# Sums of A and its transpose for batch 0 on TensorE, and new instruction sequences

## The diff under test

For batch 0 alone, `a_transposes` makes the sum of SIG and its transpose in the bank by five accumulating matmuls, and `add_a(0, ...)` is gone from GpSimd's sequence. `w_ready` of batch 0 is now raised by `lnx`. Beside it, the sequences of the DMA queue and of all four compute engines are written anew. The core of the diff, with the beginnings of the sequences up to where batch 2 begins; in the part left out, helpers are interleaved anew likewise:

```diff
+    PE_SUMS = (0,)
 ...
-            w_load(0, w_gate, 0); w_load(0, w_gate, 1); w_load(0, w_gate, 2); c_load(0, 1, 2); c_load(1, 2, 4)
-            w_load(0, w_gate, 3); x_load(0); x_load(1); w_load(1, w_up, 0); w_load(1, w_up, 1); w_load(1, w_up, 2)
-            x_load(2); w_load(1, w_up, 3); w_transpose(0, 0); w_transpose(0, 1); w_transpose(0, 2)
-            w_load(2, w_down, 0); w_load(2, w_down, 1); w_load(2, w_down, 2); w_load(2, w_down, 3)
-...
+            w_load(0, w_gate, 0); w_load(0, w_gate, 1); x_load(0); c_load(0, 1, 2); w_load(0, w_gate, 2)
+            w_load(0, w_gate, 3); w_load(1, w_up, 0); w_load(1, w_up, 1); w_load(1, w_up, 2); w_load(1, w_up, 3)
+            w_load(2, w_down, 0); w_transpose(0, 0); c_load(1, 2, 4); w_transpose(0, 1); x_load(1); x_load(2)
+            w_load(2, w_down, 1); w_load(2, w_down, 2); w_load(2, w_down, 3); w_transpose(0, 2); w_transpose(0, 3)
+            xq(0, 0); w_transpose(1, 0); w_transpose(1, 1); w_transpose(1, 2); w_transpose(1, 3); xq(0, 1)
+            xq(0, 2); xq(0, 3); w_transpose(2, 0); x_load(3); w_transpose(2, 1); w_transpose(2, 2)
+...
+                    if a in PE_SUMS:
+                        nc.tensor.matmul(at_bank(a, j)[:, :], identf[:, :], SIG[:, j, :], start=True, stop=False)
+                        for s in range(NT):
+                            last = nc.tensor.matmul(at_bank(a, j)[:, s * P:(s + 1) * P], SIG[:, s, j * P:(j + 1) * P],
+                                                    identf[:, :], start=False, stop=(s == NT - 1))
+                        last.then_inc(aT_psum, 1)
+                        continue
 ...
-            warm(8, 1); gate(0); up(0); miss_total(1); sims(2, 1); w_total(2); sims(2, 2); gate(1); sims(2, 3)
-            a_transposes(1, 0); a_transposes(1, 1); up(1); gate(2); up(2); gate(3); up(3); a_transposes(1, 2)
-            a_transposes(1, 3); gate(4); up(4); gate(5); pre(3); up(5); gate(6); up(6); down(0, 0); down(0, 1)
-...
+            warm(8, 1); gate(0); up(0); miss_total(1); sims(2, 1); w_total(2); gate(1); sims(2, 2); sims(2, 3)
+            a_transposes(1, 0); up(1); a_transposes(1, 1); a_transposes(1, 2); gate(2); up(2); gate(3)
+            a_transposes(1, 3); up(3); gate(4); gate(5); up(4); pre(3); gate(6); up(5); gate(7); up(6); pre_g(3)
+...
-            counts(0, 0, 0); counts(0, 0, 1); counts(0, 1, 0); counts(0, 1, 1); counts(0, 2, 0); evac_GT(1)
-            counts(0, 2, 1); sims(1, 0); counts(0, 3, 0); counts(0, 3, 1); tanhs(0, 0); tanhs(0, 1); sims(1, 1)
-            w_abs(1, 0); w_abs(1, 1); sims(1, 2); sims(1, 3); tanhs(0, 2); w_abs(1, 2); tanhs(0, 3); w_abs(1, 3)
-            counts(1, 0, 0); counts(1, 0, 1); counts(1, 1, 0); w_round(1, 0); counts(1, 1, 1); counts(1, 2, 0)
-            w_round(1, 1); w_round(1, 2); counts(1, 2, 1); counts(1, 3, 0); centre(0, 0); x_squares(0, 0)
-            centre(0, 1); x_squares(0, 1); centre(0, 2); x_squares(0, 2); centre(0, 3); x_squares(0, 3)
-            evac_hT(2); counts(1, 3, 1); tanhs(1, 0); tanhs(1, 1); tanhs(1, 2); evac_GT(2); w_abs(2, 3)
-            w_abs(2, 0); w_round(1, 3); w_abs(2, 1); sims(2, 0); w_abs(2, 2); sims(2, 1); tanhs(1, 3); silu(0)
-...
+            counts(0, 0, 0); counts(0, 0, 1); counts(0, 1, 0); counts(0, 1, 1); counts(0, 2, 0); counts(0, 2, 1)
+            evac_GT(1); counts(0, 3, 0); w_abs(1, 0); sims(1, 0); counts(0, 3, 1); w_abs(1, 1); w_abs(1, 2)
+            w_abs(1, 3); sims(1, 1); sims(1, 2); sims(1, 3); tanhs(0, 0); tanhs(0, 1); w_round(1, 0); tanhs(0, 2)
+            tanhs(0, 3); w_round(1, 1); w_round(1, 2); counts(1, 0, 0); counts(1, 0, 1); counts(1, 1, 0)
+            counts(1, 1, 1); w_round(1, 3); counts(1, 2, 0); centre(0, 0); counts(1, 2, 1); x_squares(0, 0)
+            counts(1, 3, 0); centre(0, 1); x_squares(0, 1); centre(0, 2); x_squares(0, 2); centre(0, 3)
+            evac_hT(2); counts(1, 3, 1); tanhs(1, 0); x_squares(0, 3); evac_GT(2); tanhs(1, 1); w_abs(2, 3)
+            w_abs(2, 0); w_abs(2, 1); w_abs(2, 2); sims(2, 0); silu(0); tanhs(1, 2); tanhs(1, 3); sims(2, 1)
+...
-            w_abs(0, 0); sim_stats(0, 0, 1); sim_stats(0, 2, 3); w_abs(0, 2); w_abs(0, 3); x_stats(0, 0, 1)
-            w_scale(0); w_quant(0, 0); w_quant(0, 1); w_quant(0, 2); x_stats(0, 2, 3); rank(0, 0); rank(0, 1)
-            rank(0, 2); rank(0, 3); sim_stats(1, 0, 1); sim_stats(1, 2, 3); note_misses(0); threshold(0)
-            general_path(0); w_scale(1); masked(0, 0); masked(0, 1); masked(0, 2); masked(0, 3); x_stats(1, 0, 1)
-            x_stats(1, 2, 3); w_quant(0, 3); w_quant(1, 0); w_quant(1, 1); x1(0, 0); x1(0, 1); w_quant(1, 2)
-            x1(0, 2); x1(0, 3); x_absmax(0, 0); x_scale(0, 0); x_absmax(0, 1); x_scale(0, 1); x_absmax(0, 2)
-            x_scale(0, 2); x_absmax(0, 3); rank(1, 0); x_scale(0, 3); x_cast(0, 0); rank(1, 1); rank(1, 2)
-...
+            w_abs(0, 0); sim_stats(0, 0, 1); sim_stats(0, 2, 3); x_stats(0, 0, 1); w_abs(0, 2); w_abs(0, 3)
+            x_stats(0, 2, 3); w_scale(0); w_quant(0, 0); w_quant(0, 1); rank(0, 0); rank(0, 1); rank(0, 2)
+            rank(0, 3); w_scale(1); sim_stats(1, 0, 1); w_quant(0, 2); sim_stats(1, 2, 3); note_misses(0)
+            threshold(0); general_path(0); masked(0, 0); masked(0, 1); masked(0, 2); masked(0, 3)
+            x_stats(1, 0, 1); x_stats(1, 2, 3); w_quant(0, 3); x1(0, 0); w_quant(1, 0); w_quant(1, 1)
+            w_quant(1, 2); w_quant(1, 3); x1(0, 1); x1(0, 2); x1(0, 3); x_absmax(0, 0); x_scale(0, 0)
+            x_absmax(0, 1); x_scale(0, 1); x_absmax(0, 2); x_scale(0, 2); x_absmax(0, 3); x_scale(0, 3)
+...
-                    G_.tensor_scalar(X[:, a, j, :], X[:, a, j, :], lnc[:, 1, j:j + 1], lnc[:, 2, j:j + 1],
-                                     ALU.mult, ALU.add)
+                    last = G_.tensor_scalar(X[:, a, j, :], X[:, a, j, :], lnc[:, 1, j:j + 1], lnc[:, 2, j:j + 1],
+                                            ALU.mult, ALU.add)
+                    if a in PE_SUMS:
+                        last.then_inc(w_ready, 1)
 ...
-            sigmoids(0, 3); first_threshold(1, 0); first_threshold(1, 1); update(1, 0, 0); update(1, 0, 1)
-            update(1, 1, 0); add_a(0, 0); add_a(0, 1); update(1, 1, 1); update(1, 2, 0); add_a(0, 2); add_a(0, 3)
-            update(1, 2, 1); ln_coef(1); update(1, 3, 0); x_round(0, 0); update(1, 3, 1); x_round(0, 1); lnx(1, 0)
-            lnx(1, 1); lnx(1, 2); lnx(1, 3); x_round(0, 2); x_round(0, 3); x_coef(0); sigmoids(1, 0)
-...
+            first_threshold(1, 0); sigmoids(0, 3); first_threshold(1, 1); update(1, 0, 0); update(1, 0, 1)
+            update(1, 1, 0); update(1, 1, 1); update(1, 2, 0); update(1, 2, 1); ln_coef(1); update(1, 3, 0)
+            x_round(0, 0); x_round(0, 1); update(1, 3, 1); x_round(0, 2); x_round(0, 3); lnx(1, 0); lnx(1, 1)
+...
```

More of the change, by code:

```diff
@@ L296, in _ @@
[L296 to L300, removed]
@@ L301, in _ @@
-            xq(3, 1); hT_rows(10); store(5); store(6); xq(3, 2); hT_rows(11); xq(3, 3); hT_rows(12); store(7)
-            hT_rows(13); hT_rows(14); store(8); store(9); store(10); hT_last(0); hT_last(1); store(11); store(12)
-            store(13); store(14); store(15)
+            w_load(0, w_gate, 0); w_load(0, w_gate, 1); x_load(0); c_load(0, 1, 2); w_load(0, w_gate, 2)
+            w_load(0, w_gate, 3); w_load(1, w_up, 0); w_load(1, w_up, 1); w_load(1, w_up, 2); w_load(1, w_up, 3)
+            w_load(2, w_down, 0); w_transpose(0, 0); c_load(1, 2, 4); w_transpose(0, 1); x_load(1); x_load(2)
@@ new lines, in _ @@
+            w_load(2, w_down, 1); w_load(2, w_down, 2); w_load(2, w_down, 3); w_transpose(0, 2); w_transpose(0, 3)
+            xq(0, 0); w_transpose(1, 0); w_transpose(1, 1); w_transpose(1, 2); w_transpose(1, 3); xq(0, 1)
+            xq(0, 2); xq(0, 3); w_transpose(2, 0); x_load(3); w_transpose(2, 1); w_transpose(2, 2)
+            w_transpose(2, 3); xq(1, 0); xq(1, 1); hT_rows(0); hT_rows(1); xq(1, 2); xq(1, 3); hT_rows(2)
+            hT_rows(3); hT_rows(4); store(0); store(1); store(2); xq(2, 0); xq(2, 1); hT_rows(5); xq(2, 2)
@@ L304, in _ @@
+            hT_rows(6); hT_rows(7); xq(2, 3); store(3); store(4); store(5); hT_rows(8); hT_rows(9); xq(3, 0)
+            xq(3, 1); xq(3, 2); store(6); xq(3, 3); hT_rows(10); hT_rows(11); hT_rows(12); store(7); store(8)
+            hT_rows(13); hT_rows(14); hT_last(0); hT_last(1); store(9); store(10); store(11); store(12); store(13)
+            store(14); store(15)
             sp.wait_ge(s_out, 16 * TILES)
@@ L438, in _ @@
             a_transposes(0, 1); a_transposes(0, 2); a_transposes(0, 3); pre(2); pre_g(2); warm(8, 0); sims(2, 0)
-            warm(8, 1); gate(0); up(0); miss_total(1); sims(2, 1); w_total(2); sims(2, 2); gate(1); sims(2, 3)
-            a_transposes(1, 0); a_transposes(1, 1); up(1); gate(2); up(2); gate(3); up(3); a_transposes(1, 2)
-            a_transposes(1, 3); gate(4); up(4); gate(5); pre(3); up(5); gate(6); up(6); down(0, 0); down(0, 1)
```

(120 more changed lines are left out.)

7 lines of the change are left out of this document (added).

## The program it belongs to

```python
# attention-like mixing, once per batch
sim = einsum('bhnd,bhmd->bnm', Q, K) / (sqrt(d) * H)      # h = ctx_512, 4 heads
threshold = top_k(sim, 153)[0][..., -1:]                  # per row
A = sigmoid(sim) * (sim >= threshold)
A = (A + swapaxes(A, -1, -2)) * 0.5
x = x + (1 - gamma) * layernorm(x) + gamma * A
# feed-forward: activations quantized to 8 bits per row, weights to -1, 0, 1
y = layernorm(x)
x = x + bitlinear(silu(bitlinear(y, w_gate)) * bitlinear(y, w_up), w_down)
```

## The kernel as it stood

| what | value |
|---|---|
| time, median of 3 (lowest to highest) | 272.76 us (272.71 to 273.06) |
| the profiled execution's own time | 272.7 us |
| its span | 269.8 us |
| busy PE, VectorE, ScalarE, GpSimd | 215.5, 215.6, 192.0, 171.2 us |
| PE busy from 0 to 75 us of the span | mostly under seven tenths of a slice |
| PE busy from 130 us to 250 us | nine tenths or more of each slice |
| mean granted TensorE clock | 0.911 |
| granted TensorE clock from 20 to 60 us | 0.59 |
| chain of waits, 47.6 to 107.7 us | runs through ScalarE, one helper behind the other |
| ScalarE busy from 60 to 80 us | 20.00 of 20 us |

### Profiler output for the unedited kernel

How to read it: one execution, slowest core, us unless ns; L and a number is a source line. 1 busy time by engine, 2 the same in 40 slices (tenths; PEclk the granted TensorE clock), 3 DMA queues, 4 the chain that set the end, 5 groups by cost and what they waited for, 6 DMA issues and landing times.

```text
span 269.8 us, 3680 instructions
## 1 busy us (share of the span) xinstructions
PE 215.5 (80%) x947; PEld 105.0 (39%) x958; DVE 215.6 (80%) x379; ACT 192.0 (71%) x325; POOL 171.2 (63%) x324
## 2 busy tenths in 40 slices
...
DMA packets 78998, 39.18 MB, mean 145 GB/s; under 512 B 67968, under 2 KB 70272, under 8 KB 78464
## 3 DMA queue, kind: packets, MB, share of 16 engines
...
...
## 4 chain that ended last, share of the span: by engine, by line
PE 31%; ACT 20%; issue 15%; DVE 15%; POOLq 6%; POOL 6%; DMA 4%; DVEq 3%; ACTq 0%
PE U L394 10%; PE DN L413 10%; PE G L380 9%; ACT junk_c L491 6%; ACT S L540 5%; DVE S L741 4%; DMA S<-S 3%; ACT WdT L533 3%; DVE amh L746 2%; DVE m L607 2%; ACT sg L516 2%; ACT junk_x L505 1%; PE TR L413 1%; POOLq L911 1%; POOL X L935 1%
## 5 line engine op out<-in xcount | busy, mean ns | idle before, releaser
L380 PE MATMUL G<-WgT,xqT 128*128 128x512 bf16 x256 | 60.5, 379 | 4.7 <-ACT sg L516 4.6
L516 ACT ACTIVATE sg<-G,gsc 128x1024 f32<-128x1024 f32 x32 | 35.6, 1112 | 40.2 <-PE G L380 36.1
L394 PE MATMUL U<-WuT,xqT 128*128 128x512 bf16 x256 | 60.5, 379 | 1.7 <-DVE S L741 1.2
L491 ACT ACTIVATE junk_c<-rows,srch 128x512 int8<-128x512 f32 (+1 forms) x72 | 51.1, 716 | 5.0 <-POOL srch L904 3.3
L741 DVE TENSOR_TENSOR S<-U,sg 128x1024 f32<-128x1024 f32 x32 | 39.0, 1218 | 14.2 <-PE U L394 11.6
L1000 POOL TENSOR_SCALAR S<-S,qh 128x2048 int16<-128x2048 f32 x15 | 31.1, 2076 | 24.7 <-DVE qh L790 23.0
L413 PE MATMUL DN<-WdT,S 128*128 128x512 bf16 x198 | 45.7, 379 | 0.5
L380 PEld LDWEIGHTS G<-WgT,xqT 128*128 128x128 bf16 x256 | 24.5, 98 | 36.4 <-issue 5.5
L394 PEld LDWEIGHTS U<-WuT,xqT 128*128 128x128 bf16 x256 | 24.5, 98 | 33.7 <-DVE S L741 5.0
L746 DVE TENSOR_REDUCE amh<-S 128x1 f32<-128x2048 f32 x15 | 34.0, 2270 | 0.1
L524 ACT ACTIVATE junk_h<-S 128x2048 int8<-128x2048 f32 x16 | 30.5, 1903 | 3.7 <-DVE S L741 3.6
...
## 6 DMA issues: line engine op xcount, KB each, us to landing
...
S<-S SPq DMA_TRANSPOSE x17, 4.3
```

The lines of the kernel that those rows point to most:

```text
L380: last = nc.tensor.matmul(G[:, c * 512:(c + 1) * 512], xqT[:, t, k, :], WgT[:, 4 * n:4 * n + 4, k, :], start=(k == 0), stop=(k == KD - 1))
L394: last = nc.tensor.matmul(U[:, c * 512:(c + 1) * 512], xqT[:, t, k, :], WuT[:, 4 * n:4 * n + 4, k, :], start=(k == 0), stop=(k == KD - 1))
L491: A(junk_c[:, j, :].bitcast(U8) if r == ROUNDS else junk_c[:, j, :], ROWS[a % 2][:, j, :], ACT.Sign, bias=nthr[:, j:j + 1], accum_out=cs[: ...
L516: A(sg[:, u % 2, :], G[:, :], ACT.Silu, scale=gsc[:, b % 2, t:t + 1]).then_inc(silu_done, 1)
```

## Measured

The kernel now needs 1.3% less time.

The changed kernel takes 269.14 us (median of 4 runs, 268.67 to 269.55), the kernel before 272.85 us beside it (272.71 to 273.06): a ratio of 0.987, 95% interval 0.9847 to 0.9893, or 3.7 us less. The profiled execution has a span of 266.9 us where it was 269.8 us. The four executions after lie in two pairs, 268.67 and 268.77 us and 269.52 and 269.55 us, at a mean granted clock of 0.93 and of 0.92, so a difference of under 1 us between two medians is not firm.

The account below looks back on a forecast made before the run. ScalarE was taken to set the pace from 28 to 110 us, PE from 130 us; 3.3 us won less 1.5 to 2 us for PE sums, part of the rest lost, about 1.2 us off: 271.5 us, range 268.2 to 275.2.

Parts of the forecast that it names:

- The direction: Whole kernel: faster by over 0.2% at chance 0.52, within 0.2% at 0.12, slower by over 0.2% at 0.36.
- The four additions taken from GpSimd: GpSimd, batch 0: removing four additions of 1.3 to 1.5 us, about 5.3 us, little of it on the path.
- ScalarE's 3.32 us wait for the search threshold: ScalarE, 28 to 110 us: w_up's sums, scale and three roundings, moved before batch 1's first counts, can fill this wait.
- The four banks of sums: TensorE, batch 0: 13 us in place of 3.6, x1(0,3) near 63 us, about 1.5 to 2 us returned.
- Part of the gain was to be lost again: PE-bound half, PE full from 130 us: its new order loses part of the remaining gain; no separate size given.
- The further bubble ahead of the last batch: Before the last batch: the new order opens another bubble; part of the slower case of about 275 us.
- the way to 275 us: Strongest slower case: late first gate plus a further bubble give about 275 us; slower by over 0.2% had chance 0.36.
- slow banks that hold the first gate back by 2 us: Batch 0, low clock: slow banks hold pre(2) and the coefficients, so the first gate starts 2 us late.

## Looking back

### Why the prediction was wrong

The direction was right, the size was not: 1.2 us off were forecast (271.5 us, from 268.2 to 275.2 us) and 3.7 us measured, 269.14 us.

**The main cause.** The new order needs the time that the four additions took on GpSimd; with that time free, the first silu starts 3.8 us earlier, at 76.72 us for 80.50 us, and the rest follows with 0.9 us given back: the span is 2.9 us shorter. It starts earlier because two engines arrive earlier together. ScalarE has 2.1 us less idle time ahead of it, and 1.7 us less work, mostly as two tanhs and one copy now stand behind the silu. GpSimd has the coefficients of batch 0 at 76.5 us for 79.2 us. Variants of both kernels, all with plain DMA copies in place of the DMA transposes, show that neither part does it alone: the kernel before took 272.07 us, with the new order alone, additions still on GpSimd, 273.58 us, with the sums moved to TensorE alone 271.73 us, and with both 268.40 us. In nine such variants, whose times reach from 268.4 to 274.2 us, the span behind the start of the first silu was 189.4 to 191.0 us, so that start sets most of the time, but up to 1.6 us arise behind it.

**The four additions taken from GpSimd, 5.3 us, were said to lie beside a full ScalarE, so that little of them is on the path.** This is the step that failed. It was true of the old order, where with the additions gone GpSimd only waited longer for ScalarE (8.3 us for 2.7 us). In the new order GpSimd is what ends last up to 76.7 us. With the sums on TensorE and four unused additions of the same size put back on GpSimd, the kernel took 272.37 us in place of 268.40 us: by those medians GpSimd's additions cost 4.0 us there, by the ratios to the kernel before 2.9 us, and the profiled spans are 3.2 us apart (269.8 and 266.6 us). With four additions still on GpSimd, real ones and no sums against unused ones and the sums, the new order took 273.58 us and 272.37 us: another 1.2 us came with the sums themselves. I priced the removal in the old order and the order by itself, and added two numbers that are not independent.

**The new order was to fill ScalarE's 3.32 us wait for the search threshold.** Half right. The wait for the threshold went, but the first rounding of w_up then waits 1.6 us for its scale, so 1.3 us of waiting was saved from 28 to 110 us. The prediction missed that silu(0) moves ahead of three other ScalarE instructions. Moved back behind them, that one instruction made the kernel 269.70 us for 268.40 us, 1.3 us by the medians and 0.8 us by ratios whose intervals overlap.

**The four banks of sums were to take 13 us, put x1(0,3), VectorE's addition of the last bank, near 63 us and so cost 1.5 to 2 us.** Mis-sized, and the sign of the last part is in doubt. I priced all four by rows from a stretch of low clock. The first bank took 3.58 us at the lower clock, the clock rose within the second (3.04 us), and the third took 1.75 us. x1(0,3) ran at 60.27 us. With bare transposes and no additions at all, silu(0) started at 76.78 us, no earlier than with the sums (76.69 us): they cost nothing there. Nor could a bank at 63 us have cost 1.5 us: the changed kernel's ScalarE comes to the centring of that row only at 63.50 us, and an addition of 0.7 us from 63 us on would end 0.2 us past it (an estimate from these rows). Behind the first silu the kernel with the sums was even the faster one, 268.40 us for 269.52 us: in the run without them TensorE's granted clock was 0.50 from 84 to 86 us and eight matmuls took 2.84 us for 1.72 us. The intervals of these two times overlap, so this gain is read from the traces and not proven. The prediction had no term for it. The Trainium skill, page "TensorE: Matmul & The Clock Gate", Part 1, knows two levels of TensorE's clock, 1.2 and 2.4 GHz; the third bank's 1.75 us beside the first's 3.58 us agrees.

**Part of the gain was to be lost again in the new second half.** About right in kind: 0.9 us of the 3.8 us was lost behind silu(0). The new order behind it, on the old first half, took 274.20 us for 272.07 us. The further bubble ahead of the last batch, named as part of the way to 275 us, did open: TensorE waits 1.55 us there for a copy by ScalarE, in the changed kernel too, where the first silu is early. It did not bring 275 us: the other half of that way, slow banks that hold the first gate back by 2 us, did not happen. What the bubble costs by itself was not tried.
